# Causal attend product: from one plain fp32 product to three passes of split operands

### What does this kernel compute?

```python
normed = _rmsnorm(hidden_states, norm_w)
v_pool = jnp.concatenate([normed, memory_state], axis=1)      # memory_state is the context, 77 rows
q = jnp.einsum('bsh,oh->bso', normed, q_w)
k = jnp.einsum('bth,oh->bto', v_pool, k_w)
logits = jnp.einsum('bsd,btd->bst', q, k) * scale
logits = jnp.where(mask[None], logits, -jnp.inf)               # causal over S, open over the context
attn = jax.nn.softmax(logits, axis=-1)
h_tilde = jnp.einsum('bst,bth->bsh', attn, v_pool)             # the attend product
alpha = jax.nn.sigmoid(jnp.einsum('bsh,oh->bso', hidden_states, gate_w) + gate_b)
return (1.0 - alpha) * hidden_states + alpha * h_tilde
```

### What was edited?

The context rows, the pool rows and the turned probabilities are each kept as a high and a low part, and the attend product goes over them in three passes. ScalarE, which before copied the pool rows and the turned probabilities, now writes their high parts; VectorE gets two new stages, `probsT_lo` at lag 9 between `h_lo` and `combine`, and `pool_lo` at lag 6 at the end of the step. The bank of the turned probabilities is free, and the attend product may start, only when the low part is written. The context rows are split in the preparation of the stage.

```diff
+        ctx = s.sb("ctx", [KEYS, B * D])
...
+            act.activation(w.ctx[0][:, :], ctx[:, :], ACT.Copy).then_inc(hi_ready, 1)
...
-            dve.wait_ge(hi_ready, 2)
+            dve.wait_ge(hi_ready, 3)
...
+            dve.tensor_tensor(w.ctx[1][:, :], ctx[:, :], w.ctx[0][:, :].bitcast(F32),
+                              ALU.subtract).then_inc(prepared, 1)
...
-        pool_v = s.sb("pool_v", [P, 2 * POS * D])
+        pool_v = [s.sb(f"pool_v{i}", [P, 2 * POS * D], F32R) for i in range(2)]
...
-        probsT = s.sb("probsT", [P, 2, (POS + 1) * P])
+        probsT = [s.sb(f"probsT{i}", [P, 2, (POS + 1) * P], F32R) for i in range(2)]
...
                 for c in range(t.slot + 1):
-                    pe.matmul(out_ps[:, 0:D], probsT[:, i, c * P:(c + 1) * P],
-                              pool_v[:, bass.ds(half(t) * (POS * D) + c * D, D)],
-                              start=(c == 0), stop=False)
-                mm = pe.matmul(out_ps[:, 0:D], probsT[0:KEYS, i, (t.slot + 1) * P:(t.slot + 2) * P],
-                               w.ctx[:, bass.ds(t.round * D, D)], start=False, stop=True)
+                    three_passes(pe, out_ps[:, 0:D], [part[:, i, c * P:(c + 1) * P] for part in probsT],
+                                 [part[:, bass.ds(half(t) * (POS * D) + c * D, D)] for part in pool_v],
+                                 start=(c == 0), stop=False)
+                mm = three_passes(pe, out_ps[:, 0:D],
+                                  [part[0:KEYS, i, (t.slot + 1) * P:(t.slot + 2) * P] for part in probsT],
+                                  [part[:, bass.ds(t.round * D, D)] for part in w.ctx], start=False, stop=True)
                 mm.then_inc(q.pv_done, 1)
...
-                act.activation(pool_v[:, bass.ds(half(t) * (POS * D) + t.slot * D, D)],
-                               normed[:, t.slot % 2, :], ACT.Copy).then_inc(q.pooled, 1)
+                act.activation(pool_v[0][:, bass.ds(half(t) * (POS * D) + t.slot * D, D)],
+                               normed[:, t.slot % 2, :], ACT.Copy).then_inc(q.pool_hi, 1)
...
-                    act.activation(probsT[:, i, group * BANK:group * BANK + n], pT_ps[:, bank, 0:n],
-                                   ACT.Copy).then_inc(q.pT_ready, 1)
+                    act.activation(probsT[0][:, i, group * BANK:group * BANK + n], pT_ps[:, bank, 0:n],
+                                   ACT.Copy).then_inc(q.pT_hi, 1)
...
+            def pool_lo(t):
+                dve.wait_ge(q.pool_hi, t.count)
+                here = bass.ds(half(t) * (POS * D) + t.slot * D, D)
+                dve.tensor_tensor(pool_v[1][:, here], normed[:, t.slot % 2, :], pool_v[0][:, here].bitcast(F32),
+                                  ALU.subtract).then_inc(q.pooled, 1)
+
+            def probsT_lo(t):
+                i = t.slot % 2
+                for group in range(groups(t.slot)):
+                    n = (min(4 * group + 4, t.slot + 2) - 4 * group) * P
+                    bank = (sum(groups(p) for p in range(t.slot)) + group) % 2
+                    dve.wait_ge(q.pT_hi, groups_before(t) + (group + 1))
+                    dve.tensor_tensor(probsT[1][:, i, group * BANK:group * BANK + n], pT_ps[:, bank, 0:n],
+                                      probsT[0][:, i, group * BANK:group * BANK + n].bitcast(F32),
+                                      ALU.subtract).then_inc(q.pT_ready, 1)
...
                      lambda at: run(at, (5, rms_norm), (11, difference), (6, add_gate_b), (5, n_lo),
-                                    (14, copy_glogits), (8, row_max), (5, h_lo), (2, combine),
-                                    (14, route), (6, q_lo)))
+                                    (14, copy_glogits), (8, row_max), (5, h_lo), (9, probsT_lo),
+                                    (2, combine), (14, route), (6, q_lo), (6, pool_lo)))
```

More of the change, by code:

```diff
@@ L1496, in prepare_causal @@
                a["ctxT"][kk * P:(kk + 1) * P, :, :]) for kk in range(KD)),
-            (w.ctx[:, :].rearrange("n (b d) -> n b d", d=D), a["ctx"].rearrange("b n d -> n b d")),
+            (ctx[:, :].rearrange("n (b d) -> n b d", d=D), a["ctx"].rearrange("b n d -> n b d")),
             (w.norm_w[:, :], a["L1_xattn_norm_w"].partition_broadcast(P)),
@@ L1555, in causal_attention @@
         w.ctxT = [s.sb(f"ctxT{i}", [P, KD, B * EVEN], F32R) for i in range(2)]
-        w.ctx = s.sb("ctx", [KEYS, B * D])
+        w.ctx = [s.sb(f"ctx{i}", [KEYS, B * D], F32R) for i in range(2)]
         w.norm_w = s.sb("norm_w", [P, D])
@@ L1653, in causal_attention @@
             "chosen_at_ready weight_ready chosen_w_ready chosen_ready")
-        (q.weighed_ready, q.gates_ready, q.pooled) = s.sems(
-            "weighed_ready gates_ready pooled")
+        (q.weighed_ready, q.gates_ready, q.pool_hi, q.pooled, q.pT_hi) = s.sems(
+            "weighed_ready gates_ready pool_hi pooled pT_hi")
         x1_loaded = [s.sem(f"x1_loaded{i}") for i in range(4)]
```

### Where does the old version spend its time?

One profiled execution on the slowest core, in us unless ns is written; L12 is line 12 of the kernel. 1 busy time (PEld: TensorE's weight loads), 2 busy tenths in 40 slices (PEclk: granted clock), 3 DMA queues, 4 the chain that ended last, 5 costly groups with the idle time before them and its releaser, 6 DMA issues. The chain is left out here.

```text
span 1678.0 us, 29853 instructions
## 1 busy us (share of the span) xinstructions
PE 1388.8 (83%) x8304; PEld 1223.2 (73%) x8305; DVE 896.0 (53%) x2317; ACT 630.0 (38%) x1320; POOL 550.5 (33%) x915
## 2 busy tenths in 40 slices
PE   1699999971299939999999982898888897499998
PEld 1699989861288828888888861787777786488887
DVE  3577677751345452222222223476757664488787
ACT  0355455530233343232323221344434443444443
POOL 1466677764400021111111105665646431000000
PEclk7799899985599969999999995599989999799999
DMA  3112222220663111111111113112212101312120
GB/s 85 49 54 78 62 63 62 61 62 19 251 213 100 63 38 48 50 50 50 45 49 50 51 45 95 41 55 58 60 58 60 43 26 45 107 46 70 48 66 26
DMA packets 115446, 109.20 MB, mean 65 GB/s; under 512 B 30512, under 2 KB 102765, under 8 KB 115341
## 3 DMA queue, kind: packets, MB, share of 16 engines
q1 hardware_dynamic: 103261, 77.40, 15.3%
q0 software_dynamic: 12080, 30.59, 5.9%
HBM read 68.66 MB, written 38.97 MB: 64 GB/s over the span
## 5 line engine op out<-in xcount | busy, mean ns | idle before, releaser
L1341 POOL DMA_INDIRECT expert_x<-xn_scratch,expert_ids x72 | 71.1, 988 | 450.5 <-DMA expert_ids<-table_scratch 204.5
L1393 PE MATMUL expert_y_ps<-expert_w,expert_gatedT 128*128 x576 | 136.3, 380 | 1.0 <-DVE expert_y L1461 1.0
L123 PE MATMUL expert_h_ps<-expert_w_hi,expert_xT 128*128 x288 | 120.7, 419 | 0.0
L2377 DVE SCALAR_TENSOR_TENSOR dense_acc<-dense_y_ps,kept_gates,dense_acc 128x256 f32<-128x256 f32 x256 | 106.0, 476 | 20.8 <-PE dense_y_ps L125 20.3
L1465 DVE TENSOR_TENSOR expert_xT<-expert_x_ps,expert_xT 128x256 fp32r<-128x256 f32 x72 | 30.6, 425 | 159.2 <-ACT expert_xT L1423 159.2
L125 PE MATMUL expert_h_ps<-expert_w_hi,expert_xT 128*128 x288 | 114.2, 396 | 0.0
L124 PE MATMUL expert_h_ps<-expert_w_lo,expert_xT 128*128 x288 | 114.1, 396 | 0.0
L1393 PEld LDWEIGHTS expert_y_ps<-expert_w,expert_gatedT 128*128 128x128 f32 x576 | 103.8, 190 | 12.5 <-issue 1.4
L1454 DVE TENSOR_TENSOR expert_gated<-expert_h_ps,expert_act_h 128x512 f32<-128x512 f32 x72 | 49.8, 692 | 115.6 <-PE expert_h_ps L125 115.6
L123 PE MATMUL shared_h_ps<-shared_xT,shared_w 128*128 128x512 f32 x128 | 51.0, 399 | 56.2 <-DVE shared_xT L1225 56.2
L559 POOL TENSOR_TENSOR cross_shifted<-cross_masked,cross_rowmax 128x1232 f32<-128x1232 f32 x32 | 72.1, 2252 | 57.5 <-DVE cross_rowmax L908 57.3
(11 more groups left out here) (299 smaller groups left out, 4335.7 us busy)
## 6 DMA issues: line engine op xcount, KB each, us to landing
y_scratch<-expert_y SPq DMA_DIRECT2D x72, 128.0 KB, 1.9
expert_w_lo<-in_L_ffn_ew POOLq DMA_DIRECT2D x16, 512.0 KB
cross_x<-in_x SPq DMA_DIRECT2D x32, 128.0 KB, 2.2
cross_x_again<-in_x SPq DMA_DIRECT2D x32, 128.0 KB, 2.1
x_scratch<-cross_x SPq DMA_DIRECT2D x32, 128.0 KB, 1.7
xn_scratch<-cross_xn SPq DMA_DIRECT2D x32, 128.0 KB, 2.8
xn1T_scratch<-cross_xn1T SPq DMA_DIRECT2D x32, 128.0 KB, 2.7
shared_xT<-xn1T_scratch SPq DMA_DIRECT2D x8, 512.0 KB, 3.9
```

Of the source, the lines that this page charges most:

```text
L123: pe.matmul(out, left[0], right[0], start=start, stop=False, skip_group_check=True)
L1341: pool.indirect_dma_start(out=x[:, i, :], out_offset=None, in_=k.xn[:, :], in_offset=bass.IndirectOffsetOnAxis(ap=ids[:, i:i + 1], axis=0) ...
L1393: mm = pe.matmul(y_ps[:, i, 0:D], gatedT[:, i, c * P:(c + 1) * P], w3[:, bass.ds(expert * (H0 // P * D) + c * D, D)], start=(c == 0), stop ...
L2377: ins = dve.scalar_tensor_tensor(out=acc[:, g, j, :], in0=y_ps[:, j, 0:D], scalar=k.gates[:, bass.ds(tile(t, j) * X + e, 1)], in1=so_far, ...
```

### What were the times without the change?

| of the page and the trace | value |
|---|---|
| span of the profiled execution | 1678.0 us, mean granted clock 0.897 |
| TensorE busy, whole span | 1388.8 us (83%) |
| VectorE busy, whole span | 896.0 us (53%) |
| ScalarE busy, whole span | 630.0 us (38%) |
| 1040 to 1440 us (causal stage): TensorE, VectorE, ScalarE busy | 331.70, 238.26, 164.28 of 400 us |
| L1856 plain attend product, TensorE | 288 instructions, 72.8 us busy |
| L1454 VectorE operation 128x512 with one operand in PSUM (expert stage) | 692 ns each |

### What was predicted before the run?

The prediction took the causal stage as bound by TensorE and VectorE handing work back and forth in 32 steps: 29 us of new waits, less 7, plus 2, gave +24, rounded to +21; 1713 us, range 1688 to 1735.

### Did it help?

New time over old: 1.0276, so slower.

The kernel after takes 1739.84 us (median of 4 runs, 1729.85 to 1746.82) against 1692.79 us for the kernel before (median of 4 runs, 1683.45 to 1703.27): 1.0276 times as long, 95% interval 1.0233 to 1.0320, 47 us slower. The profiled execution after has a span of 1728.0 us and a mean granted clock of 0.875.

The account below looks back on a forecast made before the run.

Parts of the forecast that it names:

- TensorE's gain per block: Attend product of the causal stage: three split passes take 0.35 us a block against 0.415 us plain, 12 us over 176 blocks.
- TensorE's gain in the sum: Causal stage: 7 us taken off for the part of TensorE's gain in steps where TensorE stays the limit.
- VectorE's added work and its stall: Causal stage: 43 us of new subtractions; with the stall behind ScalarE's copy, 1.9 us more a step against 1 us of slack.
- 29 us of new waits: Causal stage: VectorE's longer segment beyond its slack adds 0.9 us in each of 32 steps.
- The context rows in the preparation: Preparation of the causal stage: splitting the context rows adds 2 us.
- The clock: Causal stage: the sum of +24 us was rounded down to +21 because half-clock stretches hide some.

### Why the direction was right and the size was too small

The forecast was 1713 us, 21 us slower than before. The kernel after took 1739.84 us, 47 us slower, which is above the 1735 us that the forecast had as its upper bound.

**The main cause.** TensorE may go on to the next gate logits only when VectorE has formed the difference (the attend product, normalised, less h) and so freed the output bank. The change puts 88 subtractions into VectorE's steps, 56 for the turned probabilities and 32 for the pool, between the low part of h, an operand that VectorE writes for TensorE earlier in the step, and that difference. With the subtractions alone, and the plain product kept, the kernel took 1743.4 us, 1.0269 times the kernel before; the whole change is 1.0276 times. With the three passes alone, and no subtractions in the loop, it took 1692.11 us, 0.998 times. TensorE's wait for the difference went from 11.2 to 33.8 us. And longer waits lowered TensorE's clock for the work behind them: the mean granted clock of the stage fell from 0.93 to 0.82.

**TensorE's gain per block: right.** The prediction priced a plain block at 0.415 us and three passes at 0.35 us. After, they follow each other at 0.118 us, 0.355 us a block; over 176 blocks that is 10.6 us.

**TensorE's gain in the sum: not borne out.** The prediction credited 7 us for steps in which TensorE is the limit. With the passes alone the kernel took 0.998 times the time before (0.9943 to 1.0016), 3 us less by the medians and anything from 10 us less to 3 us more by the interval; the causal stage of one execution took 327.7 us against 325.0 before. TensorE reached the difference earlier, waited 16.4 us for it in place of 11.2, and ran at a mean clock of 0.88 in place of 0.93, so it was busy for 286.20 us in place of 287.76 although the product had become 10.6 us cheaper. The times do not exclude the credit; in the traced execution it went into the longer wait and the lower clock.

**VectorE's added work and its stall: right in kind, and nearly right in size.** The prediction counted 43 us of new work and about 1.9 us a step with the stall behind ScalarE's copy, against 1 us of slack. The work is 49.6 us: 31.8 us for 56 subtractions of the turned probabilities, which the prediction had counted as 48 and priced at 30 us, and 17.8 us for 32 of the pool, priced at 13. After, VectorE waits 29.1 us for that copy, its slacks before the difference and before the query copy shrink from 15.9 and 16.6 us to 6.7 and 2.3 us, and the wait for the difference grows by 22.6 us where 29 us of new waits were forecast. By the medians the stall is the larger part of the loss: with the same work, but the subtraction of the turned probabilities moved behind two other stages of the step, the wait for the copy fell to 8.3 us and the kernel took 1711.43 us, 1.0120 times before, which gives back 26 of the 47 us.

**The context rows in the preparation: small, but 2 us are not shown.** The first write of x3, the result of the stage, starts 1.9 us later, but the first gathered x, its input, starts at 1026.6 us after and 1026.7 us before, so that delay arises in the first steps of the pipeline and not in the preparation. No run takes the split of the context rows by itself.

**The clock: the step that failed.** The prediction rounded its sum down from 24 to 21 us, on the ground that half-clock stretches would hide some of VectorE's work. It took the clock as given and put nothing in the sum for a lower one. But the clock answers to the waits, and its term has the other sign. At the end of one wait of 2.96 us the granted clock went from 1.00 to 0.50 and was still 0.50 more than 10 us later; passes of the attend product started every 0.12 us before it and every 0.21 us behind it. With the subtractions alone TensorE runs the same instructions as before and is busy 319.87 us in place of 287.76. That is 32 us, beside 17 us of added idle time. The kernel after and the kernel with the passes alone also have the same instructions on TensorE, and it is busy for 308.63 us in the one and 286.20 us in the other. From before to after, busy time grows by 20.9 us and idle time by 24.2 us, although the product has become cheaper; the two make up the 45 us by which the stage grew. So the waits came out near the forecast (24 us of idle time against 29), and what is missing from it is the busy time at the lower clock. The test by intervention: with 216 passes that nobody needs placed ahead of the wait, the kernel after took 1720.36 us in place of 1739.84, at a stage clock of 0.90 in place of 0.82. Its waits and the added passes together were no shorter than the waits had been, 14.0 + 25 us against 33.8. The same passes in the kernel before gave 1.0016 times its time, so they are no gain by themselves.

The Trainium skill, page "TensorE: Matmul & The Clock Gate", section "HAM oscillation — how this bites in real kernels", tells of a product that waits for DMA between bursts, so that the clock is lowered and each burst starts at the low rate. By that rule the clock has two levels and falls for lack of work; the trace agrees, with stretches at 1.00 and 0.50 and a fall in the wait, though what is waited for here is VectorE and not a DMA. The same page, section "What's actually happening", puts the loss of a first warm-up under 1% of a typical span. Here, where the half clock comes back behind wait after wait, filling the waits in 12 places gave back 1.4% of the time.

**What stays open.** The causal stage, from the first to the last write of its result, was traced in one execution of each kernel, 325.0 us before and 370.7 us after, and the execution before is among the fastest of its kernel. The gains of the moved stage and of the extra passes overlap, since a shorter wait also keeps the clock, so the 47 us can't be split into a part for waits and a part for the clock that add up. Each in its own way, TensorE's busy time shows 22 to 32 us for the clock, and the extra passes gave back 24 us by the ratios but 14 us of the stage, their own cost included. Which waits lower the clock was not worked out: one of 1.25 us for the difference left it at 1.00. The pool's subtraction alone was not settled: without it the kernel took 1.0210 times the time before, with an interval (1.0140 to 1.0281) that overlaps the one of the full change. What both cures together would give was not tried.

### What carries over to other kernels?

When a change lengthens the turn of an engine that TensorE waits for, price the wait and then the work behind it at half clock; here TensorE's busy time grew by 20.9 us and its idle time by 24.2 us. In an engine that runs in order, a new stage should stand where what it needs is already there: the same subtraction two stages later in the step gave back 26 us of 47. A cheaper product on a busy TensorE is worth little in the steps where it only arrives earlier at a wait: 10.6 us less product gave 0.998 times the time (0.9943 to 1.0016).

### What did the runs show that was not expected?

Adding work made a kernel faster: 216 useless passes of 256 columns took 24 us off the kernel after, by the ratios (1.0276 to 1.0133), and took nothing off the kernel before. And less work hardly did: TensorE's 10.6 us cheaper product, by itself, left the kernel at 0.998 times its time, no change clear of the spread, with the clock of the stage at 0.88 in place of 0.93.
